# Embedding, edge sort, phase attention and node table in one block, interleaved slot by slot

## The chip, the cores and the metric

One core of a Trainium2 chip runs the whole program. The metric is device time in microseconds (us). Times and rows come from one profiled execution and from timed runs of the same kernel. Engines: PE (matmul), PEld (its weight loads), DVE (vector), ACT (scalar), POOL (GpSimd) and SP (DMA issue).

## What is computed

A small language-model tower over 64 x 256 token ids, hidden size 64, so 16384 nodes in 128 tiles of 128:

```
h = (emb_2[hash2] + emb_3[hash3] + emb_4[hash4]) / 4     # first n-1 tokens of a row get no n-gram
h = h + phase_attention(layernorm(h))   # tanh MLP -> phases; cumsum of cos/sin(k) * v, read by cos/sin(q)
x = layernorm(h)
h = h + graph_experts(x)                # 262144 edges + 16384 loops; per destination: softmax of
                                        # leaky_relu(a_src + a_dst) over its edges, weighted sum of
                                        # x @ W_gat rows, layernorm, top 2 of 4 gelu experts
h = h + head_attention(layernorm(h))    # linear attention, 16 heads of 4, layernorm of k and v
h = h + depth_mlp(layernorm(h))         # top half of the tokens of each row goes through an MLP
```

## The kernel before

The program is a row of blocks; each ends when all its engines have ended. Inside a block the engines run their own streams and wait for each other on semaphores.

`embed_and_sort` (L205): DVE hashes the ids (L345 on), then sorts 262144 edge keys (destination, then source) laid out 128 x 2048: a bitonic sort of 18 merges and one more merge against the loop keys, 189 exchanges in all. An exchange is one minimum and one maximum of 128x1024 (L393, L394). Merges above 11 start with two "turns", in which PE transposes all keys into PSUM (L490) and DVE copies one half back (L391). Last come the 16384 "tops", small exchanges of 128x64. Meanwhile POOL gathers embedding rows, 384 indirect DMAs (L293), and ACT scales them into three arrays; behind the gathers POOL sums these and computes the layer norm's mean and squares in halving steps (L302 to L317). SP stores the sorted keys (L275). The block ends with a separate small block in which POOL clears 25 semaphores (L128).

`phase_attention` (L499): 32 slots of four tiles (two token rows); PE, ACT and DVE each work on other slots of a four-stage pipeline. DVE normalises (L538), scales the result, adds the residual and sums the next layer norm (L541 to L159), adds the value bias, masks the scores (L552) and folds the phases (L556); ACT does tanh and sine (L613, L617, L624); PE transposes and multiplies (L569 to L598).

`node_table` (L645): normalised tiles, transposed and multiplied by W_gat, attention scores by DVE (L677, L680), one store of the 16384 x 24 table (L720) and a split of it into three bf16 parts (L684 to L688).

`edge_stream` (L725): loads the sorted keys (L778), DVE unpacks them into index arrays (L983 to L1005), then 68 chunks of 32 edge columns. Of each chunk POOL gathers 24 columns from the table, one indirect DMA per column of 128 edges (L828), and PE picks the other 8 by one-hot matrices and the three bf16 parts (L912). DVE scans softmax states along the edges (L1053 to L1081). In 64 of the chunks two tiles go through the four experts as well: normalised by DVE, transposed by PE (L942), multiplied (L917, L922), gelu on ACT (L877).

`head_attention` (L1390): again 32 slots in four stages. DVE centres keys and values per head (L1440, L1441), ACT squares them, DVE sums, ACT takes the root, DVE scales; POOL applies the layer norm's weights; PE forms products. Joining, gating, routing and the MLP are other blocks. `Chain.settle` waits for the engine's own earlier instructions.

## Time and profile before

| | us |
|---|---|
| median of 3 timed runs | 3867.82 (3863.99 to 3872.98) |
| profiled execution | 3871.61 |
| its span | 3869.6 |

Busy shares of the span from the page: PE 68%, PEld 56%, DVE 77%, ACT 52%, POOL 63%. A share is a mean over stages of which each has another busiest engine, so it is read by stage: the sort from the start to 576 us, sums on POOL to 719, phase attention to 936, node table and key load to 1014, edge stream to 3092, joining and gate to 3380, head attention to 3693, routing and MLP to the end. "PEclk" is the granted clock of TensorE; 0.5 is the lower of its two levels (1.2 GHz), 1.0 the upper (2.4 GHz).

### The profile page before, as it was taken

What the parts mean: (1) busy time and instruction counts of PE and PEld (TensorE: products, weight loads), DVE (VectorE), ACT (ScalarE), POOL (GpSimd) and SP (SyncE); (2) the same over time, 40 slices, a digit from 0 to 9 for tenths busy, and PEclk for the clock granted to TensorE, in tenths of its full rate; (3) what the DMA queues carried; (4) which work ended last, traced back from release to release, by engine and by line L of the source; (5) the groups of instructions that cost most, each with busy time, mean ns of one, the idle gap of its engine ahead of it and who ended that gap; (6) DMA issues with size and microseconds to landing.
All of it is one profiled execution on the core that took longest, in us unless ns stands there. A gap on an engine that the chain in (4) does not pass through costs nothing. (4 is left out here: it accounts for less than half of the span.)

```text
span 3869.6 us, 64245 instructions
## 1 busy us (share of the span) xinstructions
PE 2613.2 (68%) x20189; PEld 2170.8 (56%) x20189; DVE 2990.2 (77%) x6056; ACT 2024.8 (52%) x2698; POOL 2419.7 (63%) x2322
## 2 busy tenths in 40 slices
PE   0011110487499999999999999999999700067747
PEld 0011110366388888888888888888888600044436
DVE  9988880375488888888888888888888857777764
ACT  0000000343488878787877777777787313245423
POOL 7777778200477777777777777777777757333311
PEclk9955555797699999999999999999999955566668
DMA  2111110000322222222211222212122123100001
GB/s 67 20 21 22 21 23 20 0 0 0 52 52 47 50 53 48 46 47 53 52 46 46 46 50 49 52 46 47 46 53 52 23 76 91 28 0 0 0 0 43
DMA packets 156934, 144.33 MB, mean 37 GB/s; under 512 B 70697, under 2 KB 132537, under 8 KB 156233
## 3 DMA queue, kind: packets, MB, share of 16 engines
q1 hardware_dynamic: 88112, 109.30, 8.5%
q0 software_dynamic: 68768, 34.45, 7.5%
q8 instruction: 18, 0.29, 0.0%
q14 instruction: 36, 0.29, 0.0%
HBM read 92.78 MB, written 50.82 MB: 37 GB/s over the span
## 5 line engine op out<-in xcount | busy, mean ns | idle before, releaser
L828 POOL DMA_INDIRECT es_got<-node_table,es_src x1632 | 1577.4, 967 | 497.4 <-issue 497.4
L912 PE MATMUL es_pgot<-parts,es_pick 128*128 128x256 bf16 x13056 | 1542.3, 281 | 20.8 <-ACT es_pick L846 20.8
L912 PEld LDWEIGHTS es_pgot<-parts,es_pick 128*128 128x128 bf16 x13056 | 1303.8, 101 | 250.6 <-issue 71.5
L842 ACT ACTIVATE es_pick<-es_tmp,consts 128x512 bf16<-128x512 f32 x1088 | 679.9, 711 | 11.1 <-DMA es_tmp<-sorted_keys 11.1
L293 POOL DMA_INDIRECT ring<-in_emb,rows_now x384 | 468.1, 1219 | 125.3 <-issue 112.2
L846 ACT ACTIVATE es_pick<-es_pick,consts 128x4096 bf16<-128x4096 bf16 x136 | 503.7, 3704 | 1.0
L490 PE MATMUL turned<-consts,keys 128*128 128x128 f32 x256 | 58.1, 421 | 489.2 <-DVEq L401 489.2
L1041 DVE TENSOR_TENSOR es_hot<-es_iota,es_hi 128x1024 bf16<-128x1024 f32 x272 | 331.3, 1218 | 3.0 <-DVE es_st L1081 1.3
L1042 DVE TENSOR_TENSOR es_hot<-es_iota,es_lo 128x1024 bf16<-128x1024 f32 x272 | 330.0, 1213 | 0.0
L490 PEld LDWEIGHTS turned<-consts,keys 128*128 128x128 f32 x256 | 52.1, 226 | 494.9 <-DVEq L401 494.9
L1022 DVE TENSOR_REDUCE es_got<-es_prod 128x32 f32<-128x512 f32 x272 | 276.4, 1016 | 39.6
L1020 DVE TENSOR_TENSOR es_prod<-es_pgot,es_own 128x512 f32<-128x512 f32 x272 | 187.2, 688 | 115.7 <-PE es_pgot L912 81.0
L393 DVE TENSOR_TENSOR keys<-keys 128x1024 f32<-128x1024 f32 x173 | 212.2, 1226 | 5.9
L1081 DVE TENSOR_TENSOR_SCAN es_st<-es_ex,es_st,es_msg 128x32 f32<-128x32 f32 x1088 | 208.8, 280 | 10.0
L394 DVE TENSOR_TENSOR keys<-keys 128x1024 f32<-128x1024 f32 x173 | 210.8, 1218 | 0.0
L877 ACT ACT_TABLE_LOAD x64 | 82.1, 1283 | 224.9 <-PE ex_phid L917 224.9
L928 PE MATMUL es_counts<-es_hot 128*128 128x128 bf16 x2176 | 153.4, 220 | 67.8 <-DVE es_hot L1042 67.7
L1508 PE MATMUL a_pxt<-consts,a_x 128*128 128x128 f32 x64 | 17.6, 371 | 259.3 <-DVE a_x L1434 259.3
L821 POOL DMA_INDIRECT es_row<-node_table,first x1 | 1.2, 1162 | 305.0 <-DVEq L989 305.0
L928 PEld LDWEIGHTS es_counts<-es_hot 128*128 128x128 bf16 x2176 | 134.5, 98 | 80.3 <-issue 77.3
L1291 POOL DMA_INDIRECT gt_ring<-edge_states,gt_now x128 | 147.3, 1151 | 45.0 <-issue 38.5
L332 ACT ACT_TABLE_LOAD x8 | 10.3, 1283 | 300.7 <-DMA ring<-in_emb,rows_now 300.7
(350 smaller groups left out, 4081.8 us busy)
## 6 DMA issues: line engine op xcount, KB each, us to landing
es_tmp<-sorted_keys SPq DMA_DIRECT2D x68, 512.0 KB
es_got<-node_table,es_src POOLq DMA_INDIRECT x1632
edge_states<-es_st SPq DMA_DIRECT2D x68, 384.0 KB, 2.5
expert_outputs<-ex_y SPq DMA_DIRECT2D x64, 256.0 KB
gt_y<-expert_outputs SPq DMA_DIRECT2D x8, 2048.0 KB, 8.5
ring<-in_emb,rows_now POOLq DMA_INDIRECT x384, 2.5
out_dram<-h SPq DMA_DIRECT2D x1, 4096.0 KB, 20.7
ends<-in_edges SPq DMA_DIRECT2D x1, 2048.0 KB, 9.2
```

The costliest lines, as they stand in the source:

```text
L293: pool.indirect_dma_start(out=ring[:, r, n, t, :], out_offset=None, in_=tables[n], in_offset=bass.IndirectOffsetOnAxis(ap=rows_now[:, r, t ...
L393: ch.step(v.tensor_tensor(o[:, :, 0, :], left, right, ALU.min))
L394: ch.step(v.tensor_tensor(o[:, :, 1, :], left, right, ALU.max))
L828: pool.indirect_dma_start(out=got[:, r, k, :], out_offset=None, in_=table_dram, in_offset=bass.IndirectOffsetOnAxis(ap=src[:, n, k:k + 1]. ...
L842: a.activation(pick[:, r, half, k], away[:, r, half * 4 * P:half * 4 * P + 4 * P], ACT.Square, bias=C("away")[:, k:k + 1]).then_inc(s_act, 1)
L846: a.activation(pick[:, r, half], pick[:, r, half], ACT.Relu, scale=-1.0, bias=C("ones")).then_inc(s_pick, 1)
L912: mm = pe.matmul(p_got[:, q, c * 256:c * 256 + 256], pick[:, r, q // 2, k, at * P:at * P + P], parts[:, part, k], start=(k == 0 and part = ...
L928: mm = pe.matmul(counts, hot[:, n % 2, 0, k, :], hot[:, n % 2, 1, k, :], start=False, stop=False, skip_group_check=True)
L1022: ch.step(v.tensor_reduce(got[:, r, GC + 2 * q:GC + 2 * q + 2, 0:16], prod[:].rearrange("p c h f -> p c f h"), AX.X, ALU.add)); ch.settle()
L1041: v.tensor_tensor(hot[:, n % 2, 0], repeat(iota, OH), spread(hi[:, at], P), ALU.is_equal)
L1042: v.tensor_tensor(hot[:, n % 2, 1], repeat(iota, OH), spread(lo[:, at], P), ALU.is_equal).then_inc(s_hot, 1)
L1081: ch.step(v.tensor_tensor_scan(st[:, r, 1:, 8 + j], ex[:, 0, :, j // 4], msg[:, :, j], st[:, r, 0, 8 + j:9 + j], ALU.mult, ALU.add))
```

## The change

The three functions before `edge_stream` become one block, `front`. Each slot of four tiles goes through embedding, attention and table columns in about three steps of a loop; the pieces that DVE has in a step are issued between the sort's exchanges, at counts of exchanges that `step_time` sets. Scaling and summing of the embeddings is done by PE with diagonal matrices, straight from the gather ring, which has five slots. ACT evicts tiles with accumulated sums, squares them with accumulated sums and takes the root; it loads the root's table and the table of tanh and sine in each step. The normalised, transposed tiles of the node table are kept (`xts`), the two attention scores are folded into the projection matrix (`wx`), and the table is stored slot by slot. The key load and its unpacking move into the tail of `front`. After it 49 semaphores are cleared.

`edge_stream` starts its gathers without waiting for DVE; the experts read `xts`, two tiles per matmul operand, once with weights in the upper and once in the lower 64 rows, so its own normalising, transposing and copying go. In `head_attention` weights and bias of keys and values are centred once, and ACT squares straight from PSUM, which has two buffers now.

```diff
+RINGS = 5
+STAGES_OF_SORT = 189
+def step_time(s):
+    return 7 + 6.4 * s if s < 9 else 64.6 + 5.56 * (s - 9)
...
+            for s in range(SLOTS):
+                r = s % RINGS
+                if s >= RINGS:
+                    pool.wait_ge(s_emb, s - RINGS + 1)
+                for n in range(3):
+                    for t in range(ST):
+                        pool.indirect_dma_start(
+                            out=ring[:, r, n, t, :], out_offset=None, in_=tables[n],
...
+            def evict(s):
+                act.wait_ge(s_emb, s + 1)
+                for t in range(ST):
+                    at = (t % 2) * P + (t // 2) * D
+                    ins = a.activation(h[:, s * ST + t], p_emb[:, at:at + D], ACT.Copy, accum_out=away[:, 0, s * ST + t:s * ST + t + 1])
+                    if t == ST - 1:
+                        ins.then_inc(s_ev, 1)
+                act.wait_ge(s_ev, s + 1)
+            def squares(s, ln):
+                ch.step(a.activation(away[:, ln, slot(s)], away[:, ln, slot(s)], ACT.Copy, scale=-1.0 / D)); ch.settle()
+                for t in range(ST):
+                    col = slice(s * ST + t, s * ST + t + 1)
+                    ch.step(a.activation(junk[:, ln, t], h[:, s * ST + t], ACT.Square, bias=away[:, ln, col], accum_out=var[:, ln, col]))
+                ch.settle()
+            def root(s, ln):
+                a.activation(std[:, ln, slot(s)], var[:, ln, slot(s)], ACT.Sqrt, scale=1.0 / D, bias=C("eps")).then_inc((s_std0, s_std1)[ln], 1)
...
+            def normed(s, ln):
+                dve.wait_ge((s_std0, s_std1)[ln], s + 1)
+                ch.step(v.reciprocal(std[:, ln, slot(s)], std[:, ln, slot(s)])); ch.settle()
+                for t in range(ST):
+                    col = slice(s * ST + t, s * ST + t + 1)
+                    to = x1[:, t] if ln else x0[:, t % 2, t // 2]
+                    ins = v.tensor_scalar(to, h[:, s * ST + t], away[:, ln, col], std[:, ln, col], ALU.add, ALU.mult)
+                ins.then_inc((s_x0, s_x1)[ln], 1)
+            def split(j):
+                tiles = slice(j * 32, j * 32 + 32)
+                block_rows = tab[:, tiles, 0:16].rearrange("p (h k) f -> p k h f", k=BLOCKS)
+                part = lambda n: parts[:, n, :, j * 64:j * 64 + 64].rearrange("p k (h f) -> p k h f", f=16)
+                dve.wait_ge(s_tab, j * 8 + 8)
+                ch.step(v.tensor_copy(part(0), block_rows)); ch.settle()
+                ch.step(v.tensor_tensor(rest[:], block_rows, part(0), ALU.subtract)); ch.settle()
+                ch.step(v.tensor_copy(part(1), rest[:])); ch.settle()
+                ch.step(v.tensor_tensor(rest[:], rest[:], part(1), ALU.subtract)); ch.settle()
+                ch.step(v.tensor_copy(part(2), rest[:])); ch.settle()
...
+                if part == 0 and is_slot(s - 1):
+                    dve.wait_ge(s_u, (s - 1) * 2 + 2)
+                    v.scalar_tensor_tensor(out=u[:], in0=u[:], scalar=C("fold"), in1=u[:], op0=ALU.mult, op1=ALU.max).then_inc(s_fold, 1)
+                if part == 1:
+                    if is_slot(s):
+                        normed(s, 0)
+                    if is_slot(s - 2):
+                        normed(s - 2, 1)
+                if part == 2:
+                    if is_slot(s - 1):
+                        for b in range(SB):
+                            dve.wait_ge(s_sc, (s - 1) * SB + b + 1)
+                            v.tensor_tensor(sm[:, b], p_sc[b][:, 0:384], C("causal"), ALU.mult).then_inc(s_sm, 1)
+                    if s % 8 == 3 and s > 8:
+                        split(s // 8 - 1)
+            def between(stages):
+                while at[0] < STEPS * 3:
+                    s, part = divmod(at[0], 3)
+                    if step_time(s) + part * 1.6 > stages:
+                        break
+                    attention(s, part)
+                    at[0] += 1
...
+                if arr == "k":
+                    done[0] += 1
+                    between(done[0])
...
+            def embed(s):
+                r = s % RINGS
+                pe.wait_ge(s_landed[r], (s // RINGS + 1) * (3 * ST * 16))
+                if s >= 1:
+                    pe.wait_ge(s_xt, s)
+                if s >= 3:
+                    pe.wait_ge(s_tab, s - 2)
+                for half in range(2):
+                    for n in range(3):
+                        scale = C("embed")[:, (3 if half else n) * P:(4 if half else n + 1) * P]
+                        mm = pe.matmul(p_emb[:, half * P:half * P + P], scale,
+                                       ring[:, r, n].rearrange("p (b two) d -> p two b d", two=2)[:, half], start=(n == 0), stop=(n == 2))
+                mm.then_inc(s_emb, 1)
+            embed(0)
...
+                mm = pe.matmul(p_hid[:, n % 2, t * P:t * P + P], W("e_w1_odd" if t else "e_w1")[:, n * HID:n * HID + HID], both, start=True, stop=True)
-                pe.matmul(p_hid[:, n % 2], W("e_w1")[0:D, n * HID:n * HID + HID], xt[:], start=True, stop=True).then_inc(s_hid_p, 1)
...
-                    do(v.tensor_reduce(mu[:], groups, AX.X, ALU.add))
-                    v.scalar_tensor_tensor(out=kv[:, o], in0=spread(mu[:], C1), scalar=-1.0 / C1, in1=groups, op0=ALU.mult, op1=ALU.add).then_inc(s_cent, 1)
+            for name in ("kv_w", "kv_b"):
+                by_head = W(name).rearrange("p (g c) -> p g c", c=C1)
+                do(v.tensor_reduce(mu[:, 0:NG], by_head, AX.X, ALU.add))
+                do(v.scalar_tensor_tensor(out=by_head, in0=spread(mu[:, 0:NG], C1), scalar=-1.0 / C1, in1=by_head, op0=ALU.mult, op1=ALU.add))
```

On DVE, at the end of the sort's eighth merge, the exchanges stand one behind the other before (`keys0` and `keys1` are the two halves of the key buffer):

```order
L393 TENSOR_TENSOR keys0<-keys1 128x256x4
L394 TENSOR_TENSOR keys0<-keys1 128x256x4
L393 TENSOR_TENSOR keys1<-keys0 128x512x2
L394 TENSOR_TENSOR keys1<-keys0 128x512x2
L393 TENSOR_TENSOR keys0<-keys1 128x1024
L394 TENSOR_TENSOR keys0<-keys1 128x1024
```

After, the same exchanges (now on `fr_space`) have one step of a slot between them: fold, two normalisations, the first masks:

```order
L506 SCALAR_TENSOR_TENSOR fr_u<-fr_u,consts 128x512
L541 TENSOR_TENSOR fr_space<-fr_space 128x256x4
L542 TENSOR_TENSOR fr_space<-fr_space 128x256x4
L541 TENSOR_TENSOR fr_space<-fr_space 128x512x2
L542 TENSOR_TENSOR fr_space<-fr_space 128x512x2
L483 RECIPROCAL fr_std<-fr_std 128x4
L487 TENSOR_SCALAR fr_x0<-h,fr_away,fr_std 128x64 x4
L483 RECIPROCAL fr_std<-fr_std 128x4
L487 TENSOR_SCALAR fr_x1<-h,fr_away,fr_std 128x64 x4
L541 TENSOR_TENSOR fr_space<-fr_space 128x1024
L542 TENSOR_TENSOR fr_space<-fr_space 128x1024
L518 TENSOR_TENSOR fr_sm<-fr_pb,consts 128x384
```

Each of these pieces waits for another engine (L506 for ACT, L483 for ACT, L518 for PE), and the exchanges below it are queued behind.

On POOL, between the last sum of the layer norm and the edge stream's gathers, before:

```order
L317 TENSOR_TENSOR rstd<-e 128x128
L493 UNCONDITIONAL_BRANCH
L125 UNCONDITIONAL_BRANCH
L128 ISA x25
L124 UNCONDITIONAL_BRANCH
L817 UNCONDITIONAL_BRANCH
L821 DMA es_row<-node_table,first 128x24
L828 DMA es_got<-node_table,es_src 128x24 x1632
```

And after (`late` holds the index array that DVE fills in `front`):

```order
L345 DMA fr_ring<-in_emb,fr_rows 128x64 x384
L767 UNCONDITIONAL_BRANCH
L125 UNCONDITIONAL_BRANCH
L128 ISA x49
L124 UNCONDITIONAL_BRANCH
L852 UNCONDITIONAL_BRANCH
L854 DMA es_row<-node_table,first 128x24
L861 DMA es_got<-node_table,late 128x24 x1632
```

POOL's sums are gone, the clears have doubled, and the gathers follow the block's start.

## Rows read from the trace of the kernel before

**Rows 1.** Stages, all engines: stretch, its length, busy us (instructions), clock, DMA.

```profile
core 0: us, PE busy (x) PEld busy (x) DVE busy (x) ACT busy (x) POOL busy (x), PEclk, DMA share, GB/s
14.00:576.00 562.00, 58.05 (x256) 52.07 (x256) 496.56 (x430) 44.08 (x91) 446.59 (x370) 0.68 0.11 22
719.00:936.00 217.00, 167.31 (x1088) 137.89 (x1088) 160.35 (x353) 88.30 (x196) 0.00 (x0) 0.96 0.00 0
936.00:1014.00 78.00, 43.03 (x193) 39.97 (x193) 29.81 (x31) 13.98 (x32) 0.00 (x0) 0.50 0.32 35
1012.00:1028.00 16.00, 1.59 (x6) 0.95 (x6) 14.99 (x20) 0.75 (x2) 11.78 (x7) 0.50 0.27 74
1014.00:3092.00 2078.00, 2003.83 (x17126) 1700.69 (x17126) 1765.36 (x4115) 1599.06 (x1870) 1578.54 (x1633) 0.94 0.21 48
```

**Rows 2.** Groups: line, engine, operation, tiles, count, busy us, mean ns, idle before.

```profile
L828 POOL DMA_INDIRECT es_got<-node_table,es_src x1632 | 1577.4, 967 | 497.4 <-issue 497.4
```

**Rows 3.** Timeline: start us, duration us, engine, line, operation, tiles [idle before].

```profile
576.48 0.48 PE L490 MATMUL turned<-consts,tops 128*128 128x128 f32 x1 [18.29 <-DVEq L401]
583.70 0.34 SPq L275 DMA_DIRECT2D sorted_keys<-keys  x1
...
1014.11 1.16 POOL L821 DMA_INDIRECT es_row<-node_table,first  x1 [304.98 <-DVEq L989]
```

**Rows 4.** POOL's queue, lines L493 and L128: ns min/median/max, first and last start.

```profile
L493 POOLq DRAIN  x1: 8373/8373/8373, 708.7 to 708.7; - x1
...
L128 POOLq EVENT_SEMAPHORE_RANGE_CLEAR  x25: 37/38/47, 717.3 to 718.8; - x25
```

**Rows 5.** Groups by form, columns as in rows 2: what the sort and attention use.

```profile
L393 DVE TENSOR_TENSOR keys<-keys 128x1024 f32<-128x1024 f32 x173 | 212.2, 1226 | 5.9
L391 DVE COPY keys<-turned 128x1024 f32<-128x1024 f32 x16 | 19.6, 1224 | 58.1 <-PE turned L490 58.1
L556 DVE SCALAR_TENSOR_TENSOR a_u<-a_u,consts 128x512 f32<-128x512 f32 x32 | 23.8, 742 | 2.9 <-ACT a_u L624 2.9
L552 DVE TENSOR_TENSOR a_sm<-a_psc,consts 128x384 f32<-128x384 f32 x64 | 32.7, 552 | 4.3 <-PE a_psc L593 3.1 <-DVE rstd L159 0.2
L1457 DVE TENSOR_SCALAR a_sd<-a_sd 128x128 f32<-128x128 f32 x32 | 7.1, 221 | 1.8 <-ACT a_sd L1540 0.7
L877 ACT ACT_TABLE_LOAD x64 | 82.1, 1283 | 224.9 <-PE ex_phid L917 224.9
L1304 ACT ACTIVATE gt_y<-gt_y,gt_gates 128x64 f32<-128x64 f32 x128 | 31.4, 333 | 14.2 <-DVEq L1362 14.2
L293 POOL DMA_INDIRECT ring<-in_emb,rows_now x384 | 468.1, 1219 | 125.3 <-issue 112.2 <-POOL rows_now L289 13.1
```

**Rows 6.** Timeline, the same four matmuls early and late in phase attention.

```profile
721.12 2.04 PE L569 MATMUL a_phid<-a_xt,weights 128*128 128x256 f32 x4 [0.66 <-ACT a_xt L620]
...
803.06 1.08 PE L569 MATMUL a_phid<-a_xt,weights 128*128 128x256 f32 x4
```

**Rows 7.** DMA issues: tiles, queue, count, KB each, us from issue to landing.

```profile
es_pick<-sorted_keys SPq DMA_DIRECT2D x1, 1088.0 KB, 5.0
...
sorted_keys<-tops SPq DMA_DIRECT2D x1, 64.0 KB, 3.9
```

**Rows 8.** Groups by form: expert matmuls and phase attention's values.

```profile
L917 PE MATMUL ex_phid<-ex_xt,weights 64*128 64x256 f32 x512 | 161.8, 441 | 0.0
...
L573 PE MATMUL a_pv<-weights,a_xt 128*128 128x128 f32 x128 | 19.9, 279 | 0.0
```

**Rows 9.** Groups by form: centring in head attention.

```profile
L1440 DVE TENSOR_REDUCE a_mu<-a_pkv 128x128 f32<-128x512 f32 x32 | 22.1, 691 | 9.2 <-PE a_pkv L1492 6.6 <-DVE h L1437 2.5
L1441 DVE SCALAR_TENSOR_TENSOR a_kv<-a_mu,a_pkv 128x512 f32<-128x512 f32 x32 | 22.0, 687 | 1.1
```

**Rows 10.** Timeline: two gathers of the sort.

```profile
306.70 0.94 POOL L293 DMA_INDIRECT ring<-in_emb,rows_now  x1 [0.31 <-issue]
...
307.94 1.97 POOL L293 DMA_INDIRECT ring<-in_emb,rows_now  x1 [0.30 <-issue]
```

780 lines of the change are left out of this document (348 added, 432 removed).

## The prediction

> **What bounds the kernel now.** I read the busy time by stage first [rows 1], then the edge stream's gathers [rows 2], then the timeline where one stage hands over to the next [rows 3, 4], and last the durations of single instructions [rows 5 to 10]. The table by stage shows one engine per stage. In the sort (14 to 576) DVE is busy 496.6 of 562 us while PE works only 58.1 and ACT 44.1. In phase attention (719 to 936) PE has 167.3 and DVE 160.4 of 217 us. In the stretch of the node table (936 to 1014) nothing is busy for more than 43 of 78 us. In the edge stream (1014 to 3092) POOL shows 1578.5 busy of 2078, and the row of its 1632 gathers tells what the rest is: 497.4 us of "issue" and no wait on any engine [rows 2]. 1577.4 + 497.4 = 2074.8 us, so the gathers stand back to back and set that stage, at 1.27 us each. PE is close behind: 2003.8 of 2078 us.
>
> So the first 1014 us are a row of stages with different engines, and the 2078 us after them start when POOL has its first indices. Everything the change does in front is worth exactly what it moves the start of POOL's first edge gather, now at 1014.11 [rows 3].
>
> The profiled execution took 3871.6 us, 3.8 us (0.1%) over the median of 3867.8. I make the sum against the profile and take 3.8 off at the end.
>
> **The sort with attention inside.** Before, the large part of the sort ends at 576.5, when PE turns the tops [rows 3]. The 189 exchanges themselves stay, one minimum and one maximum of 1.23 us each [rows 5]. Into DVE's stream go, per slot of four tiles:
> - the fold, 128x512, 0.74 us [rows 5];
> - two masks, 0.55 each in the table, 1.10 [rows 5];
> - two normalisations of one reciprocal of 128x4 and four tensor_scalars of 128x64. No row has these shapes; the nearest is a tensor_scalar of 128x128 at 0.22 us [rows 5]. By it ten cost 2.2 us. The far bound below is half of it (half the columns), 1.1. I take 2.1, next to the row.
>
> That is 3.9 us a slot. 31 of the 32 slots fall before the sort's end: 121 us. Three of the four splits into bf16 parts fall there too, five instructions of 128x512 each; at the fold's price [rows 5] that is 3.7 us, at a third of the turn copy's 1.22 it is 2.0, and I take 2.3. The score weights are about 1: 8 more in all. Sum +129, bounds 98 to 138. What goes out of DVE here lay after the sort: the centring, squares and sums of the layer norm now come out of ACT's accumulators.
>
> Part of it fills waits. Each of 16 turns leaves DVE idle 3.6 us for PE's transposes, 58.1 in all [rows 5], and the new order may put a piece of attention between the turn's signal and its wait. In about half of the turns a piece stands there, mostly of one normalisation: I take -8; bounds 0 and -28.
>
> Against that stand new waits. DVE now waits in its own stream for ACT's phases, roots and PE's scores, and every exchange queued behind such a wait is late. A step has 5.56 exchanges, 13.7 us of minimum and maximum; what is left of the 562 us beside 189 exchanges (465) and 16 turns of 4.9 (copy 1.2 and wait 3.6, 78 in all) is 19, or 0.6 a step; with 3.9 of attention that is 18.2 us, plus 4.9 if a turn falls into the step. The loop on the other side runs: ACT's two table loads 2.6 [rows 5], its 16 pieces of 128x64 at 0.33 or more, 5.3 [rows 5], four tanh, a sine and four copies, some 4, so ACT alone has 13 us; PE's scores and outputs stand in between, where ACT waits. In the sort PE has little to do and its granted clock is 0.68 on average with 0.96 in attention [rows 1]; the same four matmuls took 2.04 us at the start of attention, when PE had idled, and 1.08 later [rows 6]. The pieces of PE that nobody hides (scores, outputs, second phase) are three groups of about that size, so some 6 us at the slow level and 3 at the fast one. With eight hand-overs of 0.2 the loop takes about 17.5 us at the fast clock and 20.5 at the slow one. A step without a turn then stalls up to 2.3 us, one with a turn not at all: 17 x 2.3 = 39 at the slow clock, none at the fast, and I take +30. Bounds: 5 (fast clock, a stall only where the loop starts) and 110 (3.4 us in each slot, where ACT's accumulating forms, which no row shows, are half as dear again).
>
> Large part of the sort ends at 576 + 129 - 8 + 30 = 727.
>
> **From there to the first edge gather.** Before, this took 1014.1 - 576.5 = 437.6 us: tops, sums on POOL, phase attention, node table, key load. After, from 727: tops' merge 7.2 (576.5 to 583.7 [rows 3]); the store of the tops 3.9 and the load of the keys 5.0 [rows 7], 16.5 with the hand-overs. The load now waits behind 24 table stores on SP, but those are done far earlier. Then DVE prepares the keys in three parts. They are the instructions of the old edge block's first 16 us, 15.0 of DVE [rows 1]; two steps of attention lie between them, and the last mask falls at about 16.5 + 15 + 2.5 = +34. Behind it is one chain that nothing hides: outputs, ACT's four residual pieces and four squares, root with its table load, normalisation, transposes, projection, table copy, about 10.5; a split 2.3 and the last store 2.5: +47. Then the block ends and the semaphores are cleared. Before, POOL's drain behind its long sums stands ahead of the clears, 8.4 us from 708.7; the 25 clears themselves take only 717.3 to 718.8, 0.06 each [rows 4]. After the change POOL has been done since its last table gather, so its drain should be past; 49 clears are 3 us, with the barriers 4. POOL's first edge gather: 727 + 51 = 778. That is 236 us earlier. The far bounds of this piece: 10 less, or 8.4 more if the drain comes all the same.
>
> The edge stream then has the same 1632 gathers, so its length stays, -4 for the first ones: seven take 11.8 us beside the key preparation [rows 1], 1.7 each instead of 0.97 [rows 2], and now DVE has done with it. POOL's cover is thin, though: PE has 74 us of slack in 68 chunks, about 1.1 each. Each expert's two halves become matmuls of 128 rows by 128 columns. The old ones cost 161.8 / 64 = 2.53 us a chunk [rows 8]; the nearest row for the new shape, phase attention's values, has 64 in 19.9 us, 0.31 each, so eight are 2.49 [rows 8], and the transposes of the normalised tiles go. I put it at nothing. If the doubled weight loads showed, 1.3 us over the slack in 64 chunks would be +83 at the very worst.
>
> **Head attention.** The centring of keys and values goes into the weights once: a reduction (0.691) and a scalar_tensor_tensor (0.687) leave each slot [rows 9]. 32 x 1.378 = 44 us, less 1.7 for four instructions on the weights: -42. Both stand on DVE ahead of the square on ACT and the scaling on DVE, in one chain, so I count them whole. DVE idled 9.2 us ahead of the first of the two, for PE's products, in all 32 slots [rows 9], and such waits could come back behind it. Bounds -25 and -50. Sum: -236 - 4 - 42 = -282, 3871.6 - 282 = 3589.6; less 3.8: about **3585**.
>
> **A rule to weigh.** POOL's gathers in the sort take 1.22 us in the mean [rows 5], and beside one and the same exchange one takes 0.94, the next 1.97 [rows 10]. The Trainium skill ("SBUF — State Buffer", "SBUF: two separate sides") says that a VectorE instruction in a two-port mode holds the port pair that it shares with GpSimd for its whole length, and that GpSimd cannot write the descriptors of its DMAs meanwhile. By that rule more work on DVE in the sort slows the gathers, and the change adds a fifth; the trace agrees in the slow ones, and not in the quick ones beside equally long exchanges. What it would do here is rival C.
>
> **Rivals.**
> A. The slot loop is slower than DVE almost everywhere: PE stays at 1.2 GHz through the sort and accumulating pieces on ACT cost half more. For it: the 2.04 us of four matmuls behind an idle stretch [rows 6]. Against: with nothing but its turns PE already had 0.68 in the mean of the sort [rows 1]. 3 to 4 us in each slot instead of 1: +90, about 3675. 15%.
> B. No stalls: pieces of attention hide in the turns and hand-overs are short. -30 - 20, about 3535. 15%.
> C. Gathers feed the slots too slowly: if each took 1.97 + 0.30 = 2.27 us, twelve are 27.2 us a slot against 21: +6 x 32 = 192, about 3775. Today's mean (1.22 + 0.30) gives 18.2 a slot, and five ring buffers run ahead. 3%.
> D. Slower than before: one place, the step's loop, in which DVE, ACT, PE and DVE again hand over one after the other with nothing beside it. Today's attention keeps four slots in flight and takes 217 / 32 = 6.8 us each; run strictly one after the other, with everything of DVE's exchanges waiting behind, a slot would need over 22 + 282 / 32 = 31 us to eat the whole gain. Sum of all of ACT's (13), PE's (6 to 9) and DVE's own pieces (4) with hand-overs is 27, so it decides only if exchanges also stand still throughout. 3880. 2%.
>
> **The numbers.** The forecast 65%, with its own range 3545 to 3640; A 15, B 15, C 3, D 2. The range 3520 to 3690 holds the forecast, B and most of A. A difference under 0.2% (8 us) can't be told from none here. All cases but D are faster by far more: faster 0.97, same 0.01, slower 0.02.
>
> **What would show it.** The tops' turn on PE at about 727 (700 without stalls, 800 in A); DVE's idle time ahead of fold and masks of about 1 us a slot; the first edge gather about 51 us behind the tops' turn, with the clears at 0.06 each and no 8 us drain; the edge gathers again idle only by issue and about 2070 us from first to last; head attention some 42 us shorter. Wrong would be: gathers of the edge stream that wait for free buffers, ACT or PE waiting for landed rows in the sort, or a gap between the blocks.

## The result, and the profile after

| | before | after |
|---|---|---|
| median of 8 runs each, us | 3867.55 (3863.99 to 3873.10) | 3708.71 (3702.35 to 3711.85) |
| profiled execution, us | 3871.6 | 3711.4 |
| its span | 3869.6 | 3709.6 |

The changed kernel takes 0.9586 of the time before, with a 95% interval of 0.9575 to 0.9596. The gain is 159 us. The forecast was 3585 us, a gain of 283, with a range up to 3690: the direction was right, and over two fifths of the expected gain did not come.

Where it went is read first from the busy time by stage of the changed kernel, which answers to [rows 1]. The columns are the stretch, its length, and for each engine its busy us and instructions, then TensorE's granted clock, DMA's share and GB/s. The stretches are the sort with attention inside it, its tail, the edge stream, and head attention.

```profile
14.00:827.00 813.00, 500.50 (x1972) 389.03 (x1972) 621.65 (x851) 381.99 (x1489) 483.37 (x383) 0.64 0.10 19
827.00:878.00 51.00, 22.60 (x80) 16.36 (x81) 27.94 (x71) 14.46 (x52) 0.20 (x1) 0.53 0.18 46
878.00:2957.00 2079.00, 1966.20 (x17510) 1746.15 (x17509) 1735.04 (x4034) 1576.20 (x1806) 1580.28 (x1633) 0.94 0.21 48
3248.00:3538.00 290.00, 219.23 (x640) 140.73 (x640) 219.15 (x386) 148.42 (x223) 97.09 (x96) 0.64 0.00 0
```

In the first row DVE is busy 621.65 us where it was busy 496.56 before: +125.1 us of work. But the stage grew from 562 to 813 us, so DVE's idle time grew as well, from 65.4 to 191.4 us: +126. No engine fills the stage any more: DVE, still the busiest, works in 76% of it. PE's clock is 0.64 in the mean, near its lower level of 1.2 GHz.

The waits of DVE in that stretch say what it idled for. The columns are engine and line, what ended the wait, the total in us, how often, the longest.

```profile
DVE fr_u L506 <- ACT fr_u L419: 72.1, 23, 6.9
DVE fr_std L483 <- ACT fr_std L379: 52.3, 22, 5.6
DVE fr_space L539 <- PE fr_turned L674: 52.1, 12, 10.2
DVE fr_sm L518 <- PE fr_pc L733: 5.2, 10, 0.6
```

The third row is the wait for PE's turns that was there before (58.1 us, [rows 5]). The others are new: the fold waits for the phases' tanh (72.1 us), the normalisation for ACT's roots (52.3), the masks for PE's scores (5.2). Together 129.6 us.

The hand-over to the edge stream answers to [rows 2 to 4]: PE's turn of the tops in the timeline, the semaphore clears on POOL's queue with their durations (ns min/median/max) and first and last start, POOL's first edge gather, and the group of the 1632 gathers.

```profile
827.50 0.42 PE L674 MATMUL fr_turned<-consts,fr_tops 128*128 128x128 f32 x1
```

```profile
L128 POOLq EVENT_SEMAPHORE_RANGE_CLEAR  x49: 44/44/48, 873.4 to 876.8; - x49
...
L854 POOL DMA_INDIRECT es_row<-node_table,first x1: 943/943/943, 877.8 to 877.8; - x1
```

```profile
L861 POOL DMA_INDIRECT es_got<-node_table,late x1632 | 1579.5, 968 | 497.2 <-issue 497.2
```

The first gather starts at 877.8 instead of 1014.1, 136 us earlier. The gathers are again idle by issue alone. From the first of them to the last it is 2075.5 us (2073.5 before), and from the last to the end of the span 755.0 (780.5 before). So: -136.3, +2.0, -25.5.

### The profile page after: what moved, and what is told of

Same layout as the page of the kernel before. It is cut to its first block and busy times, and to the rows that moved or that the text cites. A ratio compares the mean times of both kernels' runs of the same rounds, so it can differ in the third digit from the quotient of the medians.

```text
span 3709.6 us, 65279 instructions
## 1 busy us (share of the span) xinstructions
PE 2827.3 (76%) x21085; PEld 2391.5 (64%) x21085; DVE 2907.5 (78%) x5994; ACT 2239.4 (60%) x3840; POOL 2345.8 (63%) x2290
## 5 line engine op out<-in xcount | busy, mean ns | idle before, releaser
L861 POOL DMA_INDIRECT es_got<-node_table,late x1632 | 1579.5, 968 | 497.2 <-issue 497.2
L941 PE MATMUL es_pgot<-hash_space,es_pick 128*128 128x256 bf16 x13056 | 1513.2, 277 | 16.6 <-ACT es_pick L879 16.6
L941 PEld LDWEIGHTS es_pgot<-hash_space,es_pick 128*128 128x128 bf16 x13056 | 1301.7, 100 | 184.3 <-issue 17.0
L875 ACT ACTIVATE es_pick<-es_away,consts 128x512 bf16<-128x512 f32 x1088 | 680.5, 712 | 7.2 <-DMA es_away<-sorted_keys 6.8
L345 POOL DMA_INDIRECT fr_ring<-in_emb,fr_rows x384 | 485.1, 1263 | 220.9 <-issue 112.1
L1043 DVE TENSOR_TENSOR es_hot<-es_iota,late 128x1024 bf16<-128x1024 f32 x272 | 331.6, 1219 | 26.6 <-DVE es_st L1083 25.7
L1044 DVE TENSOR_TENSOR es_hot<-es_iota,late 128x1024 bf16<-128x1024 f32 x272 | 330.1, 1213 | 0.0
L541 DVE TENSOR_TENSOR fr_space<-fr_space 128x1024 f32<-128x1024 f32 x173 | 211.4, 1222 | 3.6
L542 DVE TENSOR_TENSOR fr_space<-fr_space 128x1024 f32<-128x1024 f32 x173 | 210.7, 1218 | 0.0
L716 PE MATMUL fr_pa<-consts,fr_x 128*128 128x128 f32 x64 | 21.5, 439 | 225.8 <-DVE fr_x L487 225.8
L948 PE MATMUL ex_phid<-xc,weights 128*128 x1024 | 177.1, 329 | 0.0
L948 PEld LDWEIGHTS ex_phid<-xc,weights 128*128 128x128 f32 x1024 | 159.5, 237 | 0.7
```

What stands on the lines that cost most here:

```text
L345: pool.indirect_dma_start(out=ring[:, r, n, t, :], out_offset=None, in_=tables[n], in_offset=bass.IndirectOffsetOnAxis(ap=rows[:, s * ST + ...
L541: ch.step(v.tensor_tensor(o[:, :, 0, :], left, right, ALU.min))
L542: ch.step(v.tensor_tensor(o[:, :, 1, :], left, right, ALU.max))
L861: pool.indirect_dma_start(out=got[:, r, k, :], out_offset=None, in_=table_dram, in_offset=bass.IndirectOffsetOnAxis(ap=src[:, n, k:k + 1]. ...
L875: a.activation(pick[:, r, half, k], away[:, r, half * 4 * P:half * 4 * P + 4 * P], ACT.Square, bias=C("away")[:, k:k + 1]).then_inc(s_act, 1)
L941: mm = pe.matmul(p_got[:, q, c * 256:c * 256 + 256], pick[:, r, q // 2, k, at * P:at * P + P], parts[:, part, k], start=(k == 0 and part = ...
```

## The experiments

The question is what made a slot of the sort slow, and why head attention gave half of what it should. Four accounts of the slot stand against each other. In the expectations P says that a step is one closed loop (ACT's evictions, squares and roots, DVE's normalisation, then PE's whole program in its order up to the second phase, then ACT's tanh, which DVE's fold waits for), and that PE's program is the long part of it; A says that ACT's work as a whole sets the step; D says that the loop by itself is short, and that DVE's own queue makes it long, since each piece waits behind exchanges; a last one lays it to PE's clock. Most kernels here ran once. The eight runs of the changed kernel lie within 9.5 us and the four of a reordered one within 20.6, so a single time that differs by less than some 10 us shows little, and the first edge gather or a stage of the trace is given beside it. For head attention S says that the wait for DVE's own scaling, which the change sets right behind that scaling, costs the time.

One step in the timeline of the changed kernel, cut to the chain (start, duration, engine, line, operation, tiles, count, and in brackets the idle time before it and what ended it):

```profile
639.65 0.47 ACT L419 ACTIVATE fr_u<-fr_pc,weights 128x256 f32<-128x256 f32 x1
...
640.61 0.23 ACT L365 ACTIVATE h<-fr_pa 128x64 f32<-128x64 f32 x1 [0.50 <-PE fr_pa L702]
...
644.97 1.28 ACT L379 ACT_TABLE_LOAD   x1
646.26 0.48 ACT L379 ACTIVATE fr_std<-fr_var,consts 128x4 f32<-128x4 f32 x2
...
647.51 0.18 DVE L483 RECIPROCAL fr_std<-fr_std 128x4 f32<-128x4 f32 x1
...
648.77 0.69 PE L716 MATMUL fr_pa<-consts,fr_x 128*128 128x128 f32 x2 [8.19 <-DVE fr_x L487]
...
655.12 0.69 PE L746 MATMUL fr_pd<-fr_val,fr_sm 128*128 128x64 f32 x2 [0.85 <-DVE fr_sm L518]
...
657.74 2.02 PE L754 MATMUL fr_pb<-fr_xt,weights 128*128 128x256 f32 x4
...
661.85 1.91 PE L763 MATMUL fr_pc<-fr_hid,weights 128*128 128x256 f32 x4
...
663.80 0.84 ACT L419 ACTIVATE fr_u<-fr_pc,weights 128x256 f32<-128x256 f32 x2 [1.32 <-PE fr_pc L763]
664.68 0.75 DVE L506 SCALAR_TENSOR_TENSOR fr_u<-fr_u,consts 128x512 f32<-128x512 f32 x1 [5.56 <-ACT fr_u L419]
```

From the end of one tanh (640.12) to the end of the next (664.64) it is 24.5 us (25.2 in the mean of the 30 steps whose folds start from 61.5 to 817.1): PE's embedding 0.45, ACT up to the second root 6.2, DVE's normalisation 2.0 (0.8 of it behind an exchange), PE 15.0 from its first transpose to the last matmul of the second phase (13.6 of them busy, the rest mostly waits for ACT's copies and the masks), tanh 0.85. PE waits 8.19 us ahead of this program for the normalised tile, and DVE 5.56 us behind it for the tanh. DVE's own work in a step is 18.2 us by the prediction's count and half a turn, 2.5: 20.7. The 3.8 us between, 31 times, are an estimate of 118 us: nearly all of the new idle time.

**The step's loop alone.** All turns and exchanges come first, and the whole of attention runs behind the sort with nothing beside it:

```diff
             def between(stages):
+                return
...
+            turn_at(1000)
             embed(0)
```

> The same front with all pieces of attention behind the sort instead of between its exchanges, so that DVE has nothing else to do when a piece is wanted (the table is stored behind the keys). It measures the slot loop by itself. Theory P: the sort ends at 570 to 580 as before, and the loop alone takes 21 to 23 us a step (24.6 less about 1.5 to 2.5 us in which the others wait for DVE), 33 steps 700 to 760 us. The prediction's sum made it 17.5 to 20.5 us. Rival D: 18 us or less, the rest of the 24.6 being waits for DVE.

Measured 4195.1 us. The row of the fold (ns min/median/max, first and last start) and the busy time by stage from 600 to 1330:

```profile
L504 DVE SCALAR_TENSOR_TENSOR fr_u<-fr_u,consts x32: 750/751/752, 597.8 to 1334.4; 128x512 f32<-128x512 f32 x32
```

```profile
600.00:1330.00 730.00, 477.43 (x1710) 376.57 (x1710) 134.90 (x418) 371.94 (x1465) 293.57 (x312) 0.57 0.09 17
```

736.6 / 31 = 23.8 us per step, with DVE busy in 18% of the time. D falls: with no exchange in its way the loop is 0.8 us over the upper end of the 21 to 23 that P says, and 3 to 6 us longer than the prediction's 17.5 to 20.5. The exchanges add little to it (24.5 in the step shown above). PE is busy 477 us of 730, at a clock of 0.57, a little lower than beside the sort.

**Without table loads.** The roots become Identity, and the table of the other functions is loaded once:

```diff
-                a.activation(std[:, ln, slot(s)], var[:, ln, slot(s)], ACT.Sqrt, scale=1.0 / D, bias=C("eps")).then_inc((s_std0, s_std1)[ln], 1)
+                a.activation(std[:, ln, slot(s)], var[:, ln, slot(s)], ACT.Identity, scale=1.0 / D, bias=C("eps")).then_inc((s_std0, s_std1)[ln], 1)
...
-                if s < STEPS - 1:
+                if s == 0:
                     one_set()
```

> The square root of the layer norms in the front is left out (its instruction becomes a linear one of the same shape), so that ACT loads one table in all instead of two in each of 33 steps. Rival A (ACT is the loop): 2.57 us less in each step, 31 steps, the first edge gather at about 800, total about 3630. Theory P: only the first of the two loads stands ahead of the roots that DVE waits for, the second runs beside DVE's normalisations and PE's transposes: 1.28 to 1.5 us a step, the first edge gather at 830 to 840, total about 3665. Rival D (DVE's places between the exchanges set the loop, the others wait for it): under 15 us in all.

Measured 3682.1 us; the first edge gather moved from 877.8 to 849.2, by 28.6. ACT lost 2.6 us a step and the loop 0.9. DVE's wait for roots fell from 52.3 to 27.4, the fold's stayed at 72.1 to the tenth. A, by which the whole 2.6 would have come, falls; so does D's 15, and P's count of what lies on the loop was too high by a third.

**ACT's first pieces earlier.** PE embeds the next slot ahead of its wait for the masks, and ACT evicts and squares it ahead of the residual, so that the roots of the next step have their sums early:

```diff
+                if is_slot(s + 1):
+                    evict(s + 1)
+                    squares(s + 1, 0)
                 if is_slot(before):
...
+                if is_slot(s + 1):
+                    embed(s + 1)
                 if is_slot(before):
```

> PE's embedding of the next slot moves from the end of the step to just ahead of the wait for the masks, and ACT's eviction and squares of it to just ahead of the residual pieces, where ACT idles 4.4 us. Behind the second phases then stand only the squares of the second layer norm and the roots. Theory P: PE's 1.5 us and ACT's wait, eviction and squares (about 0.5 + 1.0 + 1.7 us) leave the closed chain, 1.3 us of it come back because ACT reaches the residual pieces later: 2 to 3 us a step, first edge gather at 790 to 815, total 3620 to 3650. Rival D (DVE's places set the loop): under 15 us, 3695 or more.

Measured 3656.8 us; first edge gather 821.0, 56.8 earlier. DVE's waits of this kernel:

```profile
DVE fr_u L505 <- ACT fr_u L422: 69.2, 21, 7.5
DVE fr_space L538 <- PE fr_turned L673: 50.7, 13, 9.1
...
DVE fr_std L482 <- ACT fr_std L379: 1.3, 2, 0.7
```

The wait for the roots is gone (52.3 to 1.3), and the fold's wait, behind PE's program and the tanh, is what it was. That is P's picture, a little under its range: ACT's part of the loop is off it, PE's part stays. The clock is a second cause that this run does not separate: between 100 and 700 us it rose from 0.61 to 0.69, and a matmul of the first phase took 444 ns instead of 629.

**One matmul less in PE's program.** The row that adds the values' bias goes:

```diff
-                    pe.matmul(p_v, C("ones_row")[0:1], repeat(W("v_b")[0:1], ST), start=True, stop=False, skip_group_check=True)
                     for half in range(2):
-                        mm = pe.matmul(p_v[:, half * P:half * P + P], xt[:, half * P:half * P + P], W("v_w"), start=False, stop=(half == 1), skip_group_check=True)
+                        mm = pe.matmul(p_v[:, half * P:half * P + P], xt[:, half * P:half * P + P], W("v_w"), start=True, stop=True, skip_group_check=True)
```

> The changed kernel without the value bias in the front (one matmul of a row of ones by 256 columns in each step is left out, so the values lack their bias); ACT's and DVE's instructions stay. Theory P (PE's program in order is the long part of the loop): the two value matmuls and the second phase matmuls behind it come about 1 us earlier in each step, 31 steps: first edge gather at 840 to 850 instead of 878, total 3671 to 3685. Rival A (ACT's instructions and table loads) or D (DVE's places): within 8 us of 3709.

Measured 3642.1 us, first gather 812.3: 65.5 us earlier for instructions that took 1.22 us a step. PE's program is on the loop, as P says, but the effect is larger than anyone expected. The fold's wait fell from 72.1 to 33.2 and the roots' from 52.3 to 35.1. Part of it is the clock: the second phase's matmuls, right behind the removed ones, took 509 ns instead of 602 (0.66 granted instead of 0.61), while the first phase's, ahead of them, stayed at 628. Four second-phase matmuls give 0.4 us, the four value matmuls (390 ns instead of 441) 0.2, the removed work 1.2; some 0.3 of the 2.1 us a step I can't place.

**Matmuls as filler.** Dummy bf16 matmuls ahead of a step, to see whether the clock is the cause; 28 as the diff has it, and 72 in a second kernel:

```diff
+                if s >= 1 and is_slot(s):
+                    pe.wait_ge(s_u, s * 2)
+                    both = ident.bitcast(BF16)
+                    for n in range(28):
+                        pe.matmul(p_c[:, 0:256], both[:, 0:P], both, start=True, stop=True, skip_group_check=True)
```

> At the start of each step of the front loop, where PE idles some 8 us, it gets 28 matmuls of 128 columns of weights by 256 columns in bf16, whose result is overwritten. Theory P (the loop is set by PE's own program in order, from the first transposes of a slot to its second phases, about 15 us at the lower clock): the granted clock in the front goes up from about 0.55 to 0.9 or more, those 15 us become 8 to 9, a step falls from 24.6 to about 20 us, where DVE's exchanges and pieces are the bound, the first edge gather comes at 760 to 790 instead of 878, total about 3610. Rival A (ACT's accumulating pieces and table loads set the loop): the clock may go up, but the first edge gather stays within 10 us of 878, total 3700 to 3715. If the clock does not go up, the added work shows nothing or costs up to 3 us a step.

> As the kernel with 28 added matmuls a step, but with 72 of them, enough for the 8 us in which PE idles at the start of a step if it runs at the upper level, and 7 us too long if it runs at the lower. If the granted clock rises to 0.9 or more in the front, theory P gives a loop of about 20 us and the first edge gather at 770 to 800, total 3610 to 3640. If the clock stays near 0.65, a step is 5 to 7 us longer, the first edge gather comes at 1030 or later, total 3870 or more; then what the clock would give is not shown.

28 of them: 3718.4 us, first gather 10.4 later. 72: 3694.9 us, first gather 16.9 earlier. The busy time by stage from 100 to 700 us, first of the changed kernel, then with 28, then with 72:

```profile
100.00:700.00 600.00, 380.49 (x1523) 296.14 (x1521) 445.82 (x622) 291.71 (x1145) 405.24 (x329) 0.61 0.11 20
```

```profile
100.00:700.00 600.00, 451.35 (x2177) 358.23 (x2176) 442.55 (x611) 284.36 (x1121) 399.54 (x323) 0.67 0.11 20
```

```profile
100.00:700.00 600.00, 512.65 (x3294) 425.11 (x3293) 451.42 (x628) 293.46 (x1152) 413.95 (x335) 0.82 0.12 21
```

With 28, the mean clock rises only by 0.06 and the first phase's matmuls take 630 ns against 629: the level in the phases was not raised, so the run says nothing about what a higher one would give. With 72 the level differs from step to step: in 6 of the 24 steps in that stretch the four matmuls of the first phase take 1.03 to 1.08 us, in the others 1.95 to 2.02. Both of the two neighbouring steps below begin with the dummies. In the first PE then idled 2.88 us for the masks ahead of the outputs, in the second 0.49:

```profile
644.66 0.69 PE L751 MATMUL fr_pd<-fr_val,fr_sm 128*128 128x64 f32 x2 [2.88 <-DVE fr_sm L518]
...
647.28 2.02 PE L759 MATMUL fr_pb<-fr_xt,weights 128*128 128x256 f32 x4
...
656.62 8.02 PE L715 MATMUL fr_pc<-consts 128*128 128x256 bf16 x72
...
669.13 0.43 PE L751 MATMUL fr_pd<-fr_val,fr_sm 128*128 128x64 f32 x2 [0.49 <-DVE fr_sm L518]
...
670.52 1.08 PE L759 MATMUL fr_pb<-fr_xt,weights 128*128 128x256 f32 x4
```

The same four matmuls take 2.02 and 1.08 us, the two levels of [rows 6]. So the clock is a part of the loop's length: 17 us of gain with the dummies lying mostly in the 8 us in which PE had waited. Neither the 0.9 nor the 0.65 of the expectation came (0.82), and how much a program wholly at the upper level would give stays open.

**The loop cut open.** The roots stand in the middle of the step and the normalisation ahead of the fold, the table goes one step later, the embedding stands behind the scores:

```diff
-        STEPS = SLOTS + 2
+        STEPS = SLOTS + 3
...
-                before, last = s - 1, s - 2
+                before, last = s - 1, s - 3
...
+                    squares(s + 1, 0)
+                    root(s + 1, 0)
+                if is_slot(s - 2):
+                    root(s - 2, 1)
...
-                if part == 0 and is_slot(s - 1):
+                if part == 1 and is_slot(s - 1):
                     dve.wait_ge(s_u, (s - 1) * 2 + 2)
```

> The changed kernel with another order of the front's loop: ACT takes the roots of the next slot and of the one two back in the middle of a step, while PE multiplies; DVE's normalisations stand ahead of the fold, the table columns come one step later, the embedding of the next slot right behind the scores. What stays in the closed chain of a step is fold, sine, scores, masks, outputs, phases. Theory P (PE's own program in order behind ACT's roots sets the loop): the loop is then PE's 16 to 17 us at the lower clock with about 1.5 of waits, at or under DVE's own 18 to 19 us; DVE's waits for phases and roots fall from 127 us to under 50, first edge gather at 770 to 805, total 3600 to 3640. Rival A (ACT's own 15 to 16 us a step set it): waits stay over 90 us, total over 3670. Rival D (DVE's places set it): no change, 3700.

Measured 3662.4 us, first gather 831.9. DVE's waits:

```profile
DVE fr_space L542 <- PE fr_turned L677: 106.5, 16, 16.1
DVE fr_u L509 <- ACT fr_u L428: 21.5, 13, 3.6
DVE fr_std L486 <- ACT fr_std L380: 8.9, 3, 5.4
```

Fold and roots give back 94 us, and the turns take 54: a turn now stands behind a longer piece of PE's queue that itself waits for ACT, up to 16.1 us. A wait had been traded for another. The waits for phases and roots fell under 50 as P expected, and the time missed the expected 3600 to 3640. The next kernel gives the turns another place in PE's program, sets the roots behind the first tanh and the second squares behind the sine, and moves the head's wait (below). The last one differs from it by the third edit alone: the normalisation comes 0.6 of an exchange stage later.

```diff
-                turn_at(t + OFF[2] + 0.5)
+                turn_at(t + OFF[2] + 1.0)
...
+                turn_at(t + OFF[2] + 2.0)
...
-        OFF = (0.0, 1.0, 3.0)
+        OFF = (0.6, 1.0, 3.0)
```

> The reordered front loop (roots in the middle of a step) once more, with two things mended that its trace showed: PE's place for a turn of the sort stands ahead of the phase matmuls too, not only behind them (waits at turns had grown from 52 to 107 us, single ones of 11 to 16), and ACT takes the residual pieces and the first tanh ahead of the roots, the second squares behind the sine, where it idles. Head attention has the moved pause. Theory P: the loop without turns is about 18.5 us at the lower clock, next to DVE's own 18 to 19; waits at turns 50 to 70 us, for phases 20 to 40; first edge gather at 775 to 800, total 3595 to 3625. Rival (PE's whole work of 17 us and turns of 3 to 4 us at the lower clock is the bound in any order): first edge gather at 815 to 835, total 3640 to 3655.

> The best kernel so far (roots in the middle of a step, moved pause in head attention, 3591) with DVE's normalisations 0.6 of an exchange later, since DVE now waits 42 us for the roots ahead of them and not at all for the phases. If the loop has slack there, the wait goes without another in its place: 15 to 30 us less, 3560 to 3575. If the loop is as long as DVE's own work, the wait comes back ahead of fold or masks: 3585 to 3600.

The first took 3590.6 us (3582.3 to 3602.9), 0.9274 of before [0.9254, 0.9294]; its waits were 53.8 for turns, 34.9 for roots, 0.2 for the fold. The last took **3568.0 us** (3555.5 to 3573.9, 5 runs), 0.9217 of before [0.9197, 0.9237], and is 141 us faster than the changed kernel. Its busy time by stage in the sort, its waits, and the group of its gathers in the sort:

```profile
14.00:713.00 699.00, 414.62 (x1983) 318.73 (x1983) 620.87 (x846) 370.50 (x1487) 500.81 (x383) 0.74 0.12 22
```

```profile
DVE fr_space L544 <- PE fr_turned L679: 48.7, 13, 5.2
DVE fr_std L488 <- ACT fr_std L380: 12.8, 10, 3.0
DVE fr_u L511 <- ACT fr_u L430: 3.4, 7, 1.4
```

```profile
L346 POOL DMA_INDIRECT fr_ring<-in_emb,fr_rows x384 | 502.6, 1309 | 126.1 <-issue 116.4 <-DVE fr_rows L454 9.4 <-PE fr_pa L705 0.3
```

DVE's work is the same 621 us as in the changed kernel, in 699 us instead of 813; its idle time is 78 us against 65.4 in the sort before. The tops turn at 713.0. So the 126 us were not the amount of DVE's work: with the same pieces in another order, and a clock of 0.74 instead of 0.64, nearly all of them are gone. How much of it is the order alone stands below. POOL is now close behind DVE: 502.6 + 116.4 = 619 us.

**Head attention.** The changed head put into the kernel before (the rest of it unchanged), and the changed kernel with its wait for DVE's own scaling moved behind the next slot's normalisation:

```diff
                     v.tensor_tensor(x[:, r], by_half(xc[:, at(new)]), by_half(spread(rstd[:, at(new)], D)), ALU.mult).then_inc(s_x, 1)
+                if products is not None:
+                    pause(dve, s_norm, products + 1, s_spent)
...
                     v.tensor_tensor(kv[:, o], groups(o), spread(sd[:], C1), ALU.mult).then_inc(s_norm, 1)
-                    pause(dve, s_norm, qkv + 1, s_spent)
```

> The kernel before with the new head attention alone. The prediction's term was 42 us; by the two traces it is 26: 3838 to 3846. If the rest of it is lost to something in the new front (other buffers), this kernel is 42 us faster, 3824 or less.

> Head attention alone is changed: DVE's pause for its own scaling stands behind the next slot's normalisation instead of ahead of it, so that this normalisation (0.42 us before, 0.98 after the change) starts before POOL's first instruction again. Theory S (where DVE's instruction with two inputs from SBUF starts behind one of POOL, it waits for POOL): the normalisation falls back to 0.42 to 0.5 us, the addition of the residual (1.31) to 0.8 or stays, the 0.5 us of waiting ahead of it goes: 0.5 to 1 us a slot, head attention 15 to 32 us shorter, total 3677 to 3694. Rival (PE's and ACT's chain, with two table loads a slot, sets a slot): within 6 us of 3709.

The head alone gives 17.8 us by the times (3850.4 against 3868.2 on the same chip, one run each), 4 us short of the expected 3838 to 3846. Its stage, from the first normalisation to the routing, goes from 313.2 to 290.0 us, just as in the changed kernel (290.2). So the missing half is the head's own, not something from the sort. Two kinds of rows show it: the groups of the normalisation and the residual, and the timeline of one slot, first of the changed kernel and then of the kernel before:

```profile
L1444 DVE TENSOR_TENSOR a_x<-xc,rstd 128x256 f32 x28 | 24.1, 861 | 19.3 <-DVE a_kv L1465 19.3
L1447 DVE TENSOR_TENSOR h<-h,a_gj 128x256 f32 x28 | 36.8, 1314 | 0.1
```

```profile
3386.80 1.09 POOL L1489 TENSOR_TENSOR a_kv<-a_kv,weights 128x512 f32<-128x512 f32 x1 [5.46 <-DVE a_kv L1465]
3387.09 1.07 DVE L1444 TENSOR_TENSOR a_x<-xc,rstd 128x256 f32 x1 [0.48 <-DVE a_kv L1465]
```

```profile
L1434 DVE TENSOR_TENSOR a_x<-xc,rstd 128x256 f32 x28 | 11.8, 421 | 1.6
L1437 DVE TENSOR_TENSOR h<-h,a_gj 128x256 f32 x28 | 21.9, 781 | 27.0 <-ACT a_gj L1548 27.0
```

```profile
3522.55 0.42 DVE L1434 TENSOR_TENSOR a_x<-xc,rstd 128x256 f32 x1
3522.61 1.32 POOL L1478 TENSOR_TENSOR a_kv<-a_kv,weights 128x512 f32<-128x512 f32 x1 [6.86 <-DVE a_kv L1459]
```

The same product takes 0.42 us when DVE starts first and POOL 1.32; after the change DVE first waits for its own scaling, POOL starts 0.29 us ahead of it and takes 1.09, and DVE's product takes 1.07 and ends 0.27 us behind POOL's. The Trainium skill ("SBUF — State Buffer", "SBUF: two separate sides") says that VectorE and GpSimd share a port pair as an exclusive lock, and that of a VectorE operation with two SBUF inputs and a GpSimd operation that reads SBUF whichever starts first keeps it for its whole length; the trace agrees in both orders as to which of the two is drawn out.

With the wait moved, the rows of the changed kernel's L1444 and L1447 read:

```profile
L1444 DVE TENSOR_TENSOR a_x<-xc,rstd 128x256 f32 (+1 forms) x32 | 13.4, 420 | 1.6
...
L1449 DVE TENSOR_TENSOR h<-h,a_gj 128x256 f32 (+1 forms) x32 | 25.1, 783 | 34.2 <-ACT a_gj L1560 34.2
```

The product is back at 0.42 us and the pause at nothing, as S says, but the time is 3701.5 us, 7.2 under the changed kernel, and the stage 281.7, 8.5 shorter: half of S's smallest number, and nearer to the rival's "within 6 us". Most of what DVE no longer loses to itself and to POOL (18 + 14 + 15 us by the groups of both kernels) is given back: it now waits 34.2 us for the gelu of the slot before, where the changed kernel waited 3.9. ACT's chain, which the rival named, was close behind all the time.

**Both simple mends together.** The early pieces and the moved wait in one kernel:

> The two single changes that made the kernel faster, together: the embedding and its squares earlier in the step (52 us) and the moved pause in head attention (7 us). They touch different blocks: 3649 to 3652. If they are not independent, it differs from 3650 by more than 8 us.

Measured 3639.5 us (3626.8 to 3642.6), 0.9396 of before [0.9372, 0.9421], some 10 us under what was expected, which by the expectation would mean that the two are not independent; but its four runs lie 16 us apart, and the profiled execution took 3642.6. In that one the first gather (820.9) is that of the early pieces alone (821.0), and from there to the end it is 2819.9 us, as with the moved wait alone (2821.0). So the stages add up without touching each other.

## Why the prediction was right, and where it failed

The forecast was 123 us too low. By its own steps:

- **DVE's added work: right.** +129 forecast, +125.1 measured. The fold's 0.75 and the masks' 0.55 us are those of [rows 5]. The normalisation, for which no row had the shape, takes 0.98 for four tensor_scalars and 0.17 for the reciprocal, 2.3 a slot against 2.1.
- **Turns filled: the size right, by luck.** -8 forecast; the turns' wait went from 58.1 to 52.1, -6. Four of the 16 turns wait for nothing any more, but four others wait 6.8 to 10.2 us, where no wait was over 3.8 before: there the loop's excess falls on the turn, and the two kinds nearly cancel.
- **New stalls: the step that failed.** +30 forecast, 129.6 measured. The term was the length of the loop, 20.5 us at the slow clock against 20.7 of DVE's work with half a turn; it was 24.5. I had counted ACT's 13 us as serial and gave PE 6 for "scores, outputs, second phase". The chain in the timeline has it the other way round: 7 us of ACT, since the sine, the copies and the residual's pieces lie beside PE's work, and 15 of PE (13.6 busy), whose queue is in order, so that scores, node table, residual, outputs, first phase and values all stand between the normalised tile and the second phase, whether the tanh needs them or not. DVE's own piece of the chain, the normalisation between roots and transposes, was left out of the sum, though rival D counted it; it is 2.0 with its wait behind an exchange. The errors hid each other in the sum, which came out plausible. Rows 1 had the warning: 167.31 us of PE over 32 slots is 5.2 a slot at 0.96, and at twice the length of [rows 6] it is 10, not 6, before anything that the change adds to PE. The bound of 110 rested on dearer accumulating pieces; they were not dearer (below), and the stalls came in over it all the same.
- **"A step with a turn stalls not at all": wrong.** The fold waited 23 times and the roots 22 times in 31 steps, and 12 of the 16 turns waited themselves. The step shown above has a turn, and its fold waited 5.56 us.
- **Tail: right.** +51 forecast from the tops' turn to the first gather, 50.3 measured (827.5 to 877.8), with 49 clears in 3.4 us and no drain of 8 us ahead of them: POOL's drain, from 691.4 to 716.6, was long over.
- **Edge stream: nearly.** -4 forecast, +2.0 measured. The -4 came where it was put: from the first to the eighth gather it is 8.7 us instead of 13.7. The other 1624 took 7.0 us longer in all, 4 ns each, for which no run shows the cause. They idle by issue alone, so they never waited for PE's changed matmuls, as put.
- **Head attention: the right mechanism, half the size.** -42 forecast, -25.5 from the last edge gather to the end, -23.0 in the stage. The step that failed is "one chain, so I count them whole". The two instructions are gone (44.1 us), but the wait that now stands behind the scaling made POOL the first at the shared operands, and without that the gelu's chain holds DVE: with the wait moved the stage is 31.5 us shorter than before, still not 42. The far bound of -25 was where it fell.

The sum of the misses: 99.8 at the first gather (877.8 against 778), 6 in the edge stream, 16.5 behind it, and 1.1 from the profiled executions' distances to their medians: 123.

Of the rivals, A (3 to 4 us in each slot, PE at its lower level) had the place and the size, 126 us in 31 steps or 4.1 each, and half of the reason: PE's level, but not ACT's accumulating forms, and not the length of PE's program. It gave 3675 and had 15%; 10 us more at the first gather and the 23 us of edge stream and head make 3708. B, without stalls, is refuted by 129.6 us of them. C, beside which the prediction set the rule of the Trainium skill ("SBUF — State Buffer", "SBUF: two separate sides") on VectorE's two-port modes, was refuted: POOL's gathers in the sort take 1263 ns instead of 1219, and POOL waits 99.4 us for PE to free ring buffers, so it ran ahead of the slots. In the fastest version, where DVE is busy 89% of the sort, they take 1309: a little dearer, and far from the 1.97 us that C needed. The slow gathers of [rows 10] are no evidence for that rule either, as no run here shows that an exchange's minimum or maximum runs in a two-port mode. D is far off.

How the loop's 24.5 us divide between order and clock the runs settle in part. The kernel with both simple mends and the fastest one have nearly the same clock where it counts: from 100 to 700 us a matmul of the first phase takes 444 ns in the former, and in the latter

```profile
L765 PE MATMUL fr_pb<-fr_xt,weights 128*128 128x256 f32 x111 | 37.0, 462 | 0.0
```

So the clock did not help the later order, and still its tops turn at 713.0 instead of 770.6 and its first edge gather comes at 760.3 instead of 820.9. These 60.6 us are the order alone. The 56.8 us before them (877.8 to 821.0) stay undivided: with ACT's first pieces earlier the clock of that stretch rose from 0.61 to 0.69 as well. Nor did any run raise the clock in the phases throughout and leave the order as it was; the 72 dummies, with 16.9 us, come nearest.

## What to carry to other kernels

Where several engines hand a slot around a loop beside another stream, add up for each engine everything that its queue holds between what it receives and what it must pass on, at the clock that the stretch will have, and not only the pieces that the next engine needs. If that sum is longer than the stream's work for a slot, look at the place of the pieces before their price: the same 621 us of DVE took 813 us in one order and 699 in another. Price counts most on the engine that holds the loop: 1.2 us less in PE's queue made a step 2.1 us shorter. When a wait is moved onto an engine that shares operands or ports with a second one, look which of the two now starts first.

## What the runs showed of the hardware

**An accumulating activation is two rows that overlap.** Each piece with an accumulator shows a second row on ACT, here in the groups and in the timeline of the changed kernel:

```profile
L375 ACT ACTIVATE fr_junk<-h,fr_away 128x64 f32<-128x64 f32 x256 | 85.9, 337 | 2.1
L375 ACT ACTIVATION_READ_ACCUMULATOR fr_junk<-h,fr_away 128x1 f32 x256 | 47.8, 187 | 0.0
```

```profile
642.16 0.33 ACT L375 ACTIVATE fr_junk<-h,fr_away 128x64 f32<-128x64 f32 x1
642.40 0.19 ACT L375 ACTIVATION_READ_ACCUMULATOR fr_junk<-h,fr_away 128x1 f32 x1
642.49 0.33 ACT L375 ACTIVATE fr_junk<-h,fr_away 128x64 f32<-128x64 f32 x1
```

The durations add to 0.52 us, but the next piece starts 0.33 us after the one before: the price is the distance of the starts. The evictions of the same width start 0.20 us apart (0.224 and 0.207 by their durations). A step's sixteen pieces (eight squares, eight evictions and residuals) are some 4.8 us in the step shown, or 5.2 with the two small instructions between them; the prediction took 5.3 from a plain form's 0.33.

**A third of a microsecond decides an instruction's length.** POOL's start 0.29 us ahead of DVE turned a product of 0.42 us into one of 1.07.
